# Routing in two parts of 16 and 3 row tiles, and dispatch as fp32 products

### What is the reference?

```python
g = jnp.einsum('btc,ce->bte', x, w_router)          # x: LayerNorm of the rows
gate_probs = jax.nn.softmax(g, axis=-1)
...
top_k_probs, ei = jax.lax.top_k(pb, K)              # K = 2 of E = 16
flat = ei.swapaxes(0, 1).ravel()
one_hot = jax.nn.one_hot(flat, E, dtype=jnp.int32)
pos = jnp.cumsum(one_hot, axis=0) * one_hot         # rank of a row in its expert
...
buf = buf.at[ei2.ravel(), pos.ravel()].set(xr, mode='drop')   # dispatch, cap = 2 slots
...
gg = jnp.einsum('enc,ech->enh', expert_inputs, w_gate)
h = jnp.einsum('enc,ech->enh', expert_inputs, w_fc)
h = jax.nn.silu(gg) * h
o = jnp.einsum('enh,ehc->enc', h, w_proj)
```

### What does the change do?

- Gating, ranks and takes are made for 16 tiles first, and for the last 3 tiles apart. The addition of the attention into the last 3 tiles (`add`) comes after the first lot's LayerNorm scale and its logits, while ScalarE computes the exponentials.
- The 16 picks of the first lot are placed one each ahead of the first 16 waits of the second lot's chain of small operations, on VectorE.
- Dispatch has one fp32 product for each half of the channels, from `n_rows`, in place of two float32r products from `n_hi` and `n_lo`. The copies to `n_hi` on ScalarE and the subtractions to `n_lo` on GpSimd are gone.
- There are four pick buffers for two. The ranks go to PSUM banks 6 and 7.

ScalarE and TensorE:

```diff
             def normal2(t):
-                if t < NT:
-                    act.activation(n_rows[0:R, t, 0:C], h_rows[0:R, t, 0:C], ACT.Identity, bias=row_shift[0:R, t:t + 1],
-                                   scale=row_rstd[0:R, t:t + 1]).then_inc(n_made, 1)
-                if 1 <= t <= NT:
-                    act.wait_ge(n_made, t)
-                    act.activation(n_hi[0:R, t - 1, :], n_rows[0:R, t - 1, 0:C], ACT.Copy).then_inc(hi_rounded, 1)
-            for t in range(EARLY_NORMALS):
-                normal2(t)
-            for t in range(NT):
+                act.activation(n_rows[0:R, t, 0:C], h_rows[0:R, t, 0:C], ACT.Identity, bias=row_shift[0:R, t:t + 1],
+                               scale=row_rstd[0:R, t:t + 1]).then_inc(n_made, 1)
+
+            def exp_gates(lot):
+                lo, hi = LOTS[lot][0], LOTS[lot][-1] + 1
+                act.wait_ge(gate_max, lot + 1)
+                act.activation(gt1[0:R, lo:hi, :], gt1[0:R, lo:hi, :], ACT.Exp).then_inc(gate_exp, 1)
+
+            def dispatched(t):
                 act.wait_ge(disp_done, t + 1)
                 act.activation(xb[:, :, t, :, :], ps[:, t % 4, 0:2 * ES].rearrange("p (m e s) -> p m e s", m=2, e=E),
                                ACT.Copy).then_inc(disp_moved, 1)
-                normal2(t + EARLY_NORMALS)
+
+            act.wait_ge(ln2_done, 1)
+            for t in range(4):
+                normal2(t)
+            exp_gates(0)
+            for t in range(4, LATE):
+                normal2(t)
+            for t in LOTS[0]:
+                dispatched(t)
+                if t == LATE_EXP:
+                    exp_gates(1)
+                if t == LATE_NORMALS:
+                    act.wait_ge(ln2_done, 2)
+                    for late in LOTS[1]:
+                        normal2(late)
+            for t in LOTS[1]:
+                dispatched(t)
...
-            pe.wait_ge(p2v, HOT_DONE)
-            pe.matmul(ps[0:R, 4, 0:NT * E], earlier_r[0:R, :], hot[0:R, 0, :, :], start=True, stop=True)
-            pe.matmul(ps[0:R, 5, 0:NT * E], same_seq_r[0:R, :], hot[0:R, 0, :, :], start=True, stop=False)
-            pe.matmul(ps[0:R, 5, 0:NT * E], earlier_r[0:R, :], hot[0:R, 1, :, :], start=False, stop=True)\
-                .then_inc(ranked, 1)
-            for t in range(NT):
-                pe.wait_ge(rows_split, t + 1)
+            def rank(lot):
+                lo, hi = LOTS[lot][0], LOTS[lot][-1] + 1
+                pe.wait_ge(hot_made, lot + 1)
+                pe.matmul(ps[0:R, 6, lo * E:hi * E], earlier_r[0:R, :], hot[0:R, 0, lo:hi, :], start=True, stop=True)
+                pe.matmul(ps[0:R, 7, lo * E:hi * E], same_seq_r[0:R, :], hot[0:R, 0, lo:hi, :], start=True, stop=False)
+                pe.matmul(ps[0:R, 7, lo * E:hi * E], earlier_r[0:R, :], hot[0:R, 1, lo:hi, :], start=False, stop=True)\
+                    .then_inc(ranked, 1)
+
+            def dispatch(t):
+                pe.wait_ge(n_made, t + 1)
                 pe.wait_ge(disp_made, t + 1)
                 if t >= 4:
                     pe.wait_ge(disp_moved, t - 3)
                 for m in range(2):
-                    for n, first_part in ((n_hi[0:R, t, P * m:P * m + P], True),
-                                          (n_lo[0:R, t % LO_SLOTS, P * m:P * m + P], False)):
-                        last = pe.matmul(ps[:, t % 4, ES * m:ES * m + ES], n, disp[0:R, t % 2, :, :, :],
-                                         start=first_part, stop=not first_part)
+                    last = pe.matmul(ps[:, t % 4, ES * m:ES * m + ES], n_rows[0:R, t, P * m:P * m + P],
+                                     disp[0:R, t % DISPS, :, :, :], start=True, stop=True)
                 last.then_inc(disp_done, 1)
 
+            for lot in range(2):
+                rank(lot)
+                for t in LOTS[lot]:
+                    dispatch(t)
 
...
```

VectorE (the steps within `gate` are those of the old code, over the tiles of one lot; those within `taken` too):

```diff
+            def per_slot(dst, src, t, slot, made_sem):
+                dve.tensor_tensor(dst[0:R, slot, :, :, :],
+                                  src[0:R, E * t:E * t + E, :].unsqueeze(2).broadcast_to([R, E, TI, CAP]),
+                                  by_seq, ALU.mult).then_inc(made_sem, 1)
+
+            def pick(t):
+                if t >= DISPS:
+                    dve.wait_ge(disp_done, t - DISPS + 1)
+                per_slot(disp, take, t, t % DISPS, disp_made)
+
+            def gate(lot, settled, until_exp):
+                lo, hi = LOTS[lot][0], LOTS[lot][-1] + 1
+                n = hi - lo
+
+                def wide(col):
+                    return col.unsqueeze(2).broadcast_to([R, n, E])
+
+                l, g1, g2 = (x[0:R, lo:hi, :] for x in (logit, gt1, gt2))
+                col = gate_col[0:R, lo:hi]
+                settled()
+                step(dve.tensor_tensor(l, h_rows[0:R, lo:hi, CW:HW], wide(row_rstd[0:R, lo:hi]), ALU.mult))
+                settled()
+                step(dve.tensor_reduce(col, l, AX_X, ALU.max))
+                settled()
+                dve.tensor_tensor(g1, l, wide(col), ALU.subtract).then_inc(gate_max, 1)
+                until_exp()
+                dve.wait_ge(gate_exp, lot + 1)
+                step(dve.tensor_reduce(col, g1, AX_X, ALU.add))
+                settled()
+                step(dve.reciprocal(col, col))
+                settled()
+                step(dve.tensor_tensor(l, g1, wide(col), ALU.mult))
+                settled()
+                rw = rank_w[0:R, :].unsqueeze(1).broadcast_to([R, n, E])
...
+                                                      in1=l, op0=ALU.mult, op1=ALU.add))
+                        settled()
+                    else:
+                        is_hot.then_inc(hot_made, 1)
...
+            def taken(lot):
+                lo, hi = LOTS[lot][0], LOTS[lot][-1] + 1
+                g1, g2 = gt1[0:R, lo:hi, :], gt2[0:R, lo:hi, :]
+                dve.wait_ge(ranked, lot + 1)
...
+            def add_late():
+
+                for t in LOTS[1]:
+                    add(t)
+
+            find_rstd(LOTS[0], row_mv[0:R, 0:LATE, 0], row_mv[0:R, 0:LATE, 1], done=ln2_done)
+            gate(0, settled, add_late)
+            taken(0)
+            picked = 0
+
+            def settled_beside():
+
+                nonlocal picked
+                if picked < LATE:
+                    pick(picked)
+                    picked += 1
+                settled()
+
             for t in LOTS[1]:
                 step(dve.bn_aggr(row_mv[0:R, t, :], stat6[0:R, t, :]))
-            find_rstd(range(NT), row_mv[0:R, :, 0], row_mv[0:R, :, 1])
...
+            find_rstd(LOTS[1], row_mv[0:R, LATE:NT, 0], row_mv[0:R, LATE:NT, 1], settled=settled_beside, done=ln2_done)
+            gate(1, settled_beside, lambda: None)
+            assert picked == LATE
+            taken(1)
+            for t in LOTS[1]:
+                pick(t)
```

More of the change, by code:

```diff
@@ L66 @@
 ES = E * TS
-EARLY_NORMALS = 14
+DISPS = 4
 CW = C + 2
 HW = CW + E
-LO_SLOTS = 8
 EH = ES // 2
@@ L156, in tower @@
         w_proj = sb("w_proj", [P, E, C])
-        n_lo = sb("n_lo", [P, LO_SLOTS, C], F32R)
         with ExitStack() as stack:
@@ L173, in tower @@
         LATE_ROWS = 4 * C + 4 * SLOTS + 2 * C + 2 * ES + 4 * R
-        ROWS = (NT * 2 * HW + 6 * (R + E) + 4 * R + 12 + NT * 13 + E * C + LO_SLOTS * C + LATE_ROWS)
+        ROWS = (NT * 2 * HW + 6 * (R + E) + 4 * R + 12 + NT * 13 + E * C + LATE_ROWS)
         assert max(ROWS, ROWS - LATE_ROWS + CLASS) < IMAGES, (ROWS, CLASS, IMAGES)
@@ L221, in tower @@
         xb = sb("xb", [P, 2, NT, E, TS])
-        n_hi = sb("n_hi", [P, NT, C], F32R)
         logit = sb("logit", [P, NT, E])
@@ L230, in tower @@
         give = sb("give", [P, NT * E, CAP])
-        disp = sb("disp", [P, 2, E, TI, CAP], F32R)
+        disp = sb("disp", [P, DISPS, E, TI, CAP])
         ps = ctx.enter_context(nc.psum_tensor("ps", [P, 8, 512], F32))
@@ L261, in tower @@
         rows_normal = [sem("even_rows_normal"), sem("odd_rows_normal")]
-        n_made, hi_rounded, rows_split = sem("n_made"), sem("hi_rounded"), sem("rows_split")
+        n_made = sem("n_made")
         router_set, nw_moved = sem("router_set"), sem("nw_moved")
@@ L268, in tower @@
         p2v = sem("p2v")
+        ln2_done, gate_max, hot_made = sem("ln2_done"), sem("gate_max"), sem("hot_made")
         gate_exp, ranked = sem("gate_exp"), sem("ranked")
@@ L322, in class_images @@
             return GI * GROUPS[lot][0], GI * len(GROUPS[lot])
-        LN2_DONE = len(LOTS) * (2 + NR + 1) + NT + 7 + (NT - LATE) + 2 + NR
-        GATE_MAX = LN2_DONE + 3
-        HOT_DONE = GATE_MAX + 3 + 5 + 1 + 5
+        LATE_EXP, LATE_NORMALS = 9, 11
         def lot_of(t):
@@ L767, in _ @@
                 weigh(t)
-            act.wait_ge(p2v, GATE_MAX)
-            act.activation(gt1[0:R, :, :], gt1[0:R, :, :], ACT.Exp).then_inc(gate_exp, 1)
             def normal2(t):
-                if t < NT:
-                    act.activation(n_rows[0:R, t, 0:C], h_rows[0:R, t, 0:C], ACT.Identity, bias=row_shift[0:R, t:t + 1],
```

(77 more changed lines are left out.)

### What did one profiled run look like?

The page is one execution under the profiler, slowest core; times in us unless marked ns, Lnnn a source line. Parts: engine busy times, 40 slices in busy tenths (PEclk is TensorE's granted clock), DMA queues, the critical chain, the costliest instruction groups (busy, mean ns, idle before and its releaser), DMA issues.

```text
span 742.4 us, 15843 instructions
## 1 busy us (share of the span) xinstructions
PE 670.8 (90%) x5229; PEld 621.7 (84%) x5229; DVE 490.4 (66%) x1590; ACT 382.3 (52%) x793; POOL 294.0 (40%) x217
## 2 busy tenths in 40 slices
PE   2888899999999999999999999999998576189998
PEld 2778799999999999999999999999987455078877
DVE  3585676858677685868668586866776467851156
ACT  2354555555556555555655555565343454673443
POOL 2002644654546564453656445365300344340000
PEclk9799999999999999999999999999999998689999
DMA  9854072442516244251715335170022007400012
GB/s 251 246 163 126 1 205 69 134 124 75 156 42 198 55 143 118 80 143 55 198 39 158 101 97 137 61 198 9 1 74 56 21 16 209 132 1 1 0 48 81
DMA packets 56649, 74.67 MB, mean 101 GB/s; under 512 B 5203, under 2 KB 54055, under 8 KB 56615
## 3 DMA queue, kind: packets, MB, share of 16 engines
q1 hardware_dynamic: 55239, 72.80, 34.9%
q10 hardware_dynamic: 1376, 1.42, 0.7%
HBM read 69.34 MB, written 4.85 MB: 100 GB/s over the span
## 4 chain that ended last, share of the span: by engine, by line
PE 83%; DVE 10%; ACT 2%; DMA 2%; issue 1%; POOL 1%; ACTq 0%; DVEq 0%; POOLq 0%; SPq 0%
PE ps L824 30%; PE ps L983 9%; PE ps L1013 9%; PE ps L975 5%; PE ps L1262 4%; PE ps L865 3%; PE ps L889 2%; PE ps L1305 2%; PE ps L850 2%; PE ps L878 2%; PE ps L1274 2%; PE ps L1180 2%; PE ps L900 2%; PE ps L1286 1%; DMA w_conv<-in_conv_w 1%
## 5 line engine op out<-in xcount | busy, mean ns | idle before, releaser
L467 POOL TENSOR_TENSOR x_lo<-x_raw,x_hi 128x1512 fp32r<-128x1512 f32 (+1 forms) x43 | 149.9, 3486 | 264.9 <-DVE patch L1514 107.3
L824 PE MATMUL ps<-x_hi,w_hi 128*128 128x378 f32 (+1 forms) x564 | 177.7, 359 | 6.2 <-DVE x_hi L1368 3.3
L824 PE MATMUL ps<-x_lo,w_hi 128*128 128x378 f32 (+1 forms) x376 | 129.4, 344 | 0.0
L824 PE MATMUL ps<-x_hi,w_lo 128*128 128x378 f32 (+1 forms) x376 | 129.2, 344 | 0.0
L824 PEld LDWEIGHTS ps<-x_hi,w_hi 128*128 128x128 f32 x564 | 104.5, 192 | 8.5 <-DVE x_hi L1368 3.9
L1610 DVE BATCH_NORM_STATS2 stats<-tok 126x6 f32<-126x256 f32 x160 | 63.1, 420 | 50.5 <-ACT tok L619 50.5
L983 PE MATMUL ps<-qk,pe_t 128*126 128x112 f32 x640 | 82.4, 271 | 0.0
L1013 PE MATMUL ps<-spread,tok 126*128 126x112 f32 (+1 forms) x640 | 77.7, 276 | 2.8 <-DVE spread L1668 2.8
L1013 PEld LDWEIGHTS ps<-spread,tok 126*128 126x128 f32 x640 | 73.8, 192 | 5.8 <-DVE spread L1668 5.6
L983 PEld LDWEIGHTS ps<-qk,pe_t 128*126 128x126 f32 x640 | 76.7, 190 | 0.0
L563 ACT ACTIVATE pe_t<-ps 128x378 f32<-128x378 f32 (+1 forms) x96 | 46.2, 482 | 59.0 <-PE ps L824 59.0
(11 more groups left out here) (295 smaller groups left out, 1219.7 us busy)
## 6 DMA issues: line engine op xcount, KB each, us to landing
x_raw<-in_x SPq DMA_DIRECT2D x32, 756.0 KB
x_raw<-in_x SPq DMA_DIRECT2D x16, 792.0 KB
x_raw<-in_x SPq DMA_DIRECT2D x64, 94.5 KB
x_raw<-in_x SPq DMA_DIRECT2D x32, 112.2 KB
x_raw<-in_x SPq DMA_DIRECT2D x32, 99.0 KB
h_rows<-tower_rows SPq DMA_DIRECT2D x18, 127.0 KB
out_rows<-y_rows SPq DMA_DIRECT2D x18, 126.0 KB
tower_rows<-patch SPq DMA_DIRECT2D x16, 129.0 KB
```

Source lines behind the costliest of these rows:

```text
L467: pool.tensor_tensor(x_lo[:, 0:KFULL, c:c + n], x_raw[:, 0:KFULL, c:c + n], x_hi[:, 0:KFULL, c:c + n].bitcast(F32), ALU.subtract).then_inc ...
L824: mm = pe.matmul(ps[:, m, 0:w], wt[:, k, P * m:P * m + P], xt[:, k, c:c + w], start=(i == 0), stop=(i == NPR - 1))
```

### How long did it take before?

| | before |
|---|---|
| median of 3 runs | 748.09 us (746.77 to 749.4) |
| the profiled execution, its own time | 743.89 us |
| its span | 742.4 us |
| mean granted TensorE clock | 0.968 |
| busy: TensorE, VectorE, ScalarE, GpSimd | 670.8, 490.4, 382.3, 294.0 us |
| last product of the attention | starts at 631.37 us |
| first product of expert 0 | 665.88 us |

### What was predicted before the run?

No engine was taken as saturated: a chain of VectorE's gating, dispatch, then expert 0 sets the end. Expert 0 at 669.6 against 665.88 us, 3.7 lost or some 3 with overlap, gave 751.2 us, 8 in 10 between 747.6 and 754.8.

### Did it help?

Change in run time: +0.54%.

The kernel became slower: 749.09 us median (747.14 to 753.99, 20 runs) beside 746.59 us of the kernel before on the same chips (741.73 to 749.4, 20 runs). The ratio is 1.0054, with a 95% interval of 1.0038 to 1.007, that is 4.0 us (2.8 to 5.2). It is not the ratio of the two medians, which lie 2.5 us apart; the means of the 20 runs lie 3.7 us apart. The profiled execution has a span of 747.8 us for 742.4, a difference of 5.4 us.

The account below looks back on a forecast made before the run.

Parts of the forecast that it names:

- The dispatch would begin near 648.1 us: First dispatch product, 2.7 us earlier than 650.82: first lot's gating no longer follows late additions alone and handles 256 elements for 304.
- 16 tiles, 3.5 of them at half clock, would end near 662.8 us: Dispatch on TensorE: 3.5 tiles at 1.5 us until the clock rises, 12.5 at 0.75, so tile 15 ends near 662.8.
- The late chain would put tile 16 at 666.7 us: Second lot's gating: after tile 11 (about 660), pick 15, exponentials, 13 small steps, ranks, takes, pick, by roughly 0.2 us each.
- Three tiles at 0.75 us and a move end at 669.6: Last three dispatch tiles after 666.7, then expert 0: against 665.88 before, 3.7 us lost, or some 3 with better overlap.
- a clock that falls in the late pause: TensorE's clock falling again in the pause before the late tiles, named as the tail on the other side, without a size.
- The fp32 products as a cost of their own: Dispatch: four fp32 passes a tile, 0.75 us at full clock, 1.5 at half, where the two-part form took 0.85 at half.
- The way to the other side: Clock rises early and late chain hides behind the picks: expert 0 near 663.9, kernel 746.1 us; faster by over 0.3%: 0.13.

### Why was the prediction right, and where it was not?

The main cause: the second lot of three tiles is gated in a serial chain that ends only behind the 16 tiles' dispatch. TensorE stands for 3.3 us ahead of tile 16 (663.05 to 666.35), and then runs most of the last tiles at the half clock, 1.7 us more. With the second lot's top-2 choice left out and its rank products placed ahead of tile 14, the stretch from the attention's last reciprocal to expert 0 fell from 40.56 to 35.69 us, beside 35.42 in the kernel before. The whole kernel then took 0.999 (0.9961 to 1.0019) of the time of the kernel before, where the changed kernel takes 1.0054 (1.0038 to 1.007).

- **Time and direction.** The forecast was 751.2 us, some 3 us more than before. The kernel got slower by 0.54%, about 4.0 us (2.8 to 5.2), at a median of 749.09 us. Range and direction held. The rise was put too low, by about 1 us; the median is still 2.1 us under the forecast, since the forecast stood on a median of 3 runs (748.09 us) and over 20 runs the kernel before took 746.59.
- **The dispatch would begin near 648.1 us.** It began at 648.08. But the reason given, fewer elements and hidden late additions, is only a part. With one lot and fp32 products the dispatch already begins 1.1 us earlier behind the reciprocal (19.27 for 20.36 us), since GpSimd no longer subtracts beside the gating: the product with `rank_w` took 0.47 us for 0.80. The two lots give the other 1.9 us (17.37 us). The 2.7 us were an estimate without a sum and without GpSimd's part, so that the total was met is in part luck. The Trainium skill's "SBUF — State Buffer", section "Who interferes with whom", says that a VectorE instruction with two SBUF inputs contends with a GpSimd instruction that reads SBUF. By that rule the trace agrees for the product with `rank_w` (0.80 and 0.47 us), but not for every two-input operation beside GpSimd: the comparison that makes `hot` took 0.47 us in the kernel before.
- **16 tiles, 3.5 of them at half clock, would end near 662.8 us.** They ended at 663.05. At the full clock a tile took 0.75 us, as reckoned. The clock rose 5.1 us behind the first product, close to the 5.2 of the forecast, but in five kernels with the change or a part of it this took anywhere from 3.1 to 5.1 us, so this too is in part luck.
- **The late chain would put tile 16 at 666.7 us.** It was at 666.35, 6.4 us behind tile 11, and the links were the forecast ones: pick 15 behind tile 11, exponentials, small steps, ranks, takes, pick. The sizes of the links were off and evened out: 14 small steps took 3.3 us, where the forecast has 13 at 0.2 us, 2.6 in all; the other links took 3.1 us, where the rest of its 6.7 us leaves 4.1.
- **"Three tiles at 0.75 us and a move end at 669.6."** This is the step that failed. The three tiles took 4.19 us and not 2.25, because the clock fell to half around the pause, and expert 0 began at 671.27. With ten products whose results nobody reads in that pause, the same tiles took 2.51 us. The prediction named a clock that falls in the late pause only as a tail outside the sum, when it belonged in it. The Trainium skill's "TensorE: Matmul & The Clock Gate", section "What's actually happening", says that the throttled clock is the default, "and activity releases the throttle." The windows agree: 0.50 after TensorE's idle gating, 1.00 from 654 us, 0.50 again at 668 us.
- **The fp32 products as a cost of their own.** The prediction's costs began with them, and a one-lot kernel reckoned the same way would lose 2.4 us. It lost 0.7 us: 1.8 us more in the dispatch (16.12 for 14.33), 1.1 us won in the gating. The clock rose 3.1 us behind the first product there and 5.3 in the kernel before; with the same rise the loss would be about 1.8 us (an estimate). With two lots kept and the float32r products put back, the stretch was still 3.4 us longer than before, and TensorE's pause grew to 5.3 us. There the small steps between the picks took 0.59 to 0.70 us beside GpSimd's subtractions, for 0.15 in the changed kernel, which has none.
- **The way to the other side.** It asked for an early rise of the clock and a chain hidden behind the picks. The kernel with the chain cut short came near a tie (35.69 for 35.42 us), and it had something of both: its clock rose 3.2 us behind the first product, worth about 0.9 us (an estimate). One lot with fp32 and the clock kept full took 34.19 us in that stretch, 1.2 less than before, while its ratio, 0.9992 (0.9965 to 1.002), shows no difference that can be told.

What stays open: the medians carry differences of several us from ahead of the stretch, so the parts rest on one trace for each kernel. With the clock full the split costs 1.8 us, and the half clock in the last three tiles adds 1.7. Whether the split also delays the first rise of the clock (another 1.0 us against one lot) is not shown. That the clock would fall at the same place in every execution wasn't shown either.

### What carries over to other kernels?

Splitting off a small late lot does not shorten its chain in proportion: one step of it took 0.24 us for 3 tiles where it took 0.46 us for 16, so the chain must end before the large lot's work does. Count, from the last point at which the chain is freed to go on, how much work the busy engine still has: here 3.1 us of dispatch against a chain of 6.4 us. The pause of TensorE cost twice here, 3.3 us as idle time and 1.7 as half clock behind it. So compare kernels whose clocks rise at different moments with care: a rise 2 us earlier is worth about 1 us of this dispatch. And work taken from GpSimd can return time on VectorE, in operations that the change doesn't touch.

### What did the runs show of the hardware?

- In the changed kernel the granted clock fell to half around a pause of 3.3 us that held three small rank products, and the fall showed just after work had begun again (1.00 until 666 us, 0.70 in 666 to 668). With two lots and float32r products it fell inside the pause: the dispatch's products had ended at 665.1, and 666 to 668 shows 0.73. Ten unread fp32 products of 142 columns in the changed kernel's pause kept it at 1.00.
- The half clock at the start of the dispatch lasted 3.1 to 5.3 us in six traces. In three of them TensorE does the same work from the attention's last reciprocal to the first dispatch product, and it still lasted 5.1 us (the changed kernel), 4.1 (with unread products only in the late pause) and 3.2 (with only the late chain cut short).
- At the full clock a pass of an fp32 product of 224 columns is recorded about every 0.19 us (64 in 12.47 us), with two records for a product. A float32r product of 224 columns came every 0.21 us at half clock and every 0.11 us at the full one.
- Beside GpSimd's subtractions some VectorE operations took about four times as long (0.59 to 0.70 us for 0.15), while the picks beside them stayed at 0.38 us.
- The attention's last reciprocal, upstream of the change, came anywhere from 630.3 to 635.7 us in eight traces, in the order of the granted clock in 600 to 620 us: 1.00 in the three at 630.3 to 630.7, 0.98 and 0.94 in the two at 632.9 and 633.1, and 0.77 to 0.78 in the three at 635.2 to 635.7.
